# Work moved between four engines at the border of attention and experts in an eight-core transformer kernel

## The chip, the cores and the metric

The kernel runs on the eight cores of one Trainium2 chip, each core on its own sequence with the same program; the cores don't exchange data. The metric is the device time of the slowest core in microseconds (us). A core has TensorE (PE, matmuls), VectorE (DVE), ScalarE (ACT), GpSimd (POOL) and the DMA queues (here mostly SyncE's, SP). The engines run their own instruction streams in order and meet at semaphores.

## The reference

Each core computes two transformer layers on 1024 tokens of 256 channels. The first layer has linear attention and two feed-forward parts and lies wholly ahead of the change. The second is softmax attention with 16 heads, then a mixture of 8 experts, each half with a residual:

```python
x = x + attention(layernorm(x))          # q, k, v by a latent of 64; softmax; out-projection Wo, bias bo
n = layernorm(x)
weights = routing(n @ Wr)                # [tokens, 8]: sigmoid, zone, exp, top 2 as a fallback, normalised
gate, up = n @ Wg[e], n @ Wu[e]          # 8 experts, 256 -> 256
h = silu(gate) * up
x = x + sum_e weights[:, e] * (h @ Wd[e])
```

## The kernel before, in words

**Precision.** Weights and activations are split into a high and a low part of 16 bits, and a product is made of three matmuls (high x high, high x low, low x high; `split_product`, L1104). So an activation needs a high part (a copy to 16 bits) and a low part (the difference) before it can be multiplied: for the normalised tokens these are `xT_his` (L884) and `xT_los` (L1534), for an expert's hidden values `hmoe_hi` (ACT, L1069) and POOL's loop at L859 to L865, whose instruction stands at L864.

**Tiling.** Tokens are handled in two halves of 512 (i = 0, 1). In the experts, `GATE_ORDER` numbers 32 units j, each one expert e, one half i and one block m of 128 hidden channels: j = 0 to 3 are experts 0 and 1 on the first half, j = 4 to 7 the same on the second half, then four for each further expert. A unit is: on PE `gate_up(j)` (L1442; 12 matmuls of 512 columns into two banks, which alternate with j), on ACT `silu_of(j)` (L1063), on DVE `hidden(j)` (L1810; silu times the up product, the instruction at L1814), on ACT `hmoe_hi(j)`, on POOL the low part. `gate_up(j)` waits for `hidden(j - 2)` (its banks), `silu_of(j)` for the low part of unit j - 4 (its slot). The product with Wd, `down(e)` (L1479), needs all low parts of its expert and the banks that DVE's `weigh(e - 1)` (L1906) has emptied.

**Attention.** Column products (PE, L1371), exponentials (ACT, L1054) and products with the values (PE, L1383) run in 64 bursts of four. `row_max` (DVE, L1745) makes row maxima ahead of them. ACT's `out_of_unit` (L1026) takes a finished unit of 8 bursts out of its bank. DVE turns it (`invert_sums`, L1773, L1777), it is scaled on POOL or, for the last, on DVE (`scale_outputs`, L572), and turned back (`turn_back`, L1785, L1788), which counts `att1_done`. `out_attention` (PE, L1388, L1393) projects it out, for the first half at bursts 58 and 59, for the second after the last values.

**Between attention and experts**, for each half: `residual3` (DVE, L1800, L1805, with the statistics at L1512), `norm_aggr`, the root on POOL (`rstds`, L749), `norm_apply` (DVE, L1526, L1531; four instructions), eight transposes on PE (`transposes`, L1120, L1126), high parts by ACT (L891), low parts by DVE (L1551), then `gate_up`. For the first half PE's transposes and ACT's two copies lie at burst 62 (`ROUTER_BURST`, L1058), inside the softmax. The order on each engine is written out by hand: PE at L1453 to L1477, ACT at L1077 to L1096, DVE at L1816 to L1838, POOL at L848 to L865. The second half's out-projection stands behind `gate_up(1)`, whose bank 6 is the output bank of the attention (`o_done`).

**Routing.** After `gate_up(5)` PE makes 48 small routing products; DVE then works through 28 steps in a chain (L1856 to L1902, some on ACT), with `hidden(6)` and `hidden(7)` between them; `hidden(8)` comes after the last.

**POOL** also splits the weights Wd (`down_weights`, L843) and, ahead of most of that, negates the first 512 keys of each of the four head groups (`negate_keys`, L837, L840). PE reads a negated group in `difference` alone, which runs for units of the first group.

Of the kernel before, what the change touches and what calls it, by code (L numbers as in the profile page):

```python
# [38 lines left out]
TT = TOKENS // P  # L39
NB = 512  # L40
IB = TOKENS // NB
KC = D // P
# [8 lines left out]
GROUPS, GH = 4, 4  # L51
# [7 lines left out]
UNITS = GROUPS * IB  # L59
# [25 lines left out]
ROUTER_BURST = 62  # L85
# [7 lines left out]
NORM_IN, NORM_FFN, NORM_EXPAND, NORM_PROJECT, NORM_ROUTER = range(5)  # L93
EPS_X, EPS_LN = 1e-5, 1e-6
T_LN1, T_FFN, T_EXPAND, T_PROJECT, T_ROUTER = range(5)
T_BANK = (4, 0, 0, 4, 0)
# [28 lines left out]
def build(nc, a, out):  # L125
# [3 lines left out]
    with ctx:  # L129
# [530 lines left out]
        def _(pool):  # L660
# [176 lines left out]
            def negate_keys(g):  # L837

                pool.wait_ge(k_loaded[g] if g else first_k_loaded, STACK_LOADED)
                pool.tensor_scalar(ks_negated[g], ks[:, g, :, 0:NB], -1.0, 1.0, ALU.mult, ALU.mult)\  # L840
                    .then_inc(k_negated, 1)
# [5 lines left out]

            for e in range(2):  # L848
                down_weights(split_d[e])
            for g in range(GROUPS):  # L850
                negate_keys(g)
            for e in range(2, EXPERTS):
                down_weights(split_d[e])
            for k in range(UNITS - 1):
# [1 line left out]
            for s in range(2):  # L856
                rstds(NORM_ROUTER, s, 0)

            for e in range(EXPERTS):  # L859
                for j in range(4 * e, 4 * e + 4):  # L860
                    of, i, m = GATE_ORDER[j]
                    at = slice(i * NB, (i + 1) * NB)
                    pool.wait_ge(hmoe_hi_done, j + 1)
                    pool.tensor_tensor(h_moe[1][:, of % 2, m, at], silu[:, j % 4, :],  # L864
                                       h_moe[0][:, of % 2, m, at], ALU.subtract).then_inc(hmoe_lo_done, 1)  # L865
# [3 lines left out]
        def _(act):  # L869
# [14 lines left out]
            def xT_his(n, i):  # L884

                at = slice(i * NB, (i + 1) * NB)
                for c in range(KC):
                    k = KC * i + c
                    if n not in gtmp:
                        act.wait_ge(xT_full, 4 * n + k + 1)  # L890
                        act.activation(xT[0][:, c, at], bank[T_BANK[n] + k][:], ACT.Copy).then_inc(xT_hi_done, 1)  # L891
                    elif c:

                        act.wait_ge(xT_full, 4 * n + k + 1)
                        for to in (xT[0][:, c, at], gtmp[n][:, k, :]):
                            act.activation(to, bank[T_BANK[n] + k][:], ACT.Identity, bias=beta[:, c:c + 1],
                                           scale=gamma[:, c:c + 1]).then_inc(last_affine, 1)
# [147 lines left out]
            for n in range(UNITS * BURSTS):  # L1045
                u, r = divmod(n, BURSTS)
                if r == BURSTS - 2 and u + 1 < UNITS:
                    maxima_to_rows(u + 1)
                for hh in range(GH):
                    tile = n * GH + hh  # L1050
                    act.wait_ge(cols_full, tile + 1)
                    if n >= 2 and hh == 0:
                        act.wait_ge(av_done, n - 1)
                    act.activation(probs[:, tile % P_SLOTS, :], col_bank((exp_done, tile + 1))[:], ACT.Exp,  # L1054
                                   scale=SCALE).then_inc(exp_done, 1)
                if r == 0 and u:
                    out_of_unit(u - 1)
                if n == ROUTER_BURST:  # L1058
                    xT_his(T_ROUTER, 0)
            out_of_unit(UNITS - 1)  # L1060

# [11 lines left out]
                act.activation(h_moe[0][:, e % 2, m, i * NB:(i + 1) * NB], silu[:, j % 4, :], ACT.Copy)\  # L1074
                    .then_inc(hmoe_hi_done, 1)

            for j in range(4):  # L1077
                silu_of(j)
                if j:
                    hmoe_hi(j - 1)  # L1080
            xT_his(T_ROUTER, 1)
            for j in range(4, 6):
                silu_of(j)
                hmoe_hi(j - 1)

# [15 lines left out]
        def _(pe):  # L1101
# [340 lines left out]
            def gate_up(j):  # L1442

                e, i, m = GATE_ORDER[j]
                if j >= 2:
                    pe.wait_ge(hmoe_done, j - 1)
                for w, at, sig in ((wg, 4, gate_full), (wu, 5, up_full)):
                    split_product(bank[at + 2 * (j % 2)][:],
                                  (lambda part, c: w[part][:, e, c, m * P:(m + 1) * P], KC),
                                  x_cols(i * NB, (i + 1) * NB),  # L1450
                                  lows(T_ROUTER, i) if j in (0, 4) else None).then_inc(sig, 1)
# [3 lines left out]
            pe.wait_ge(exp_done, UNITS * BURSTS * GH)  # L1455
            gate_up(0)

            pe.wait_ge(o_done, UNITS)
            gate_up(1)
            pe.wait_ge(att1_done, UNITS)  # L1460
            for tp in range(2, 4):
                for t in range(2):
                    out_attention(tp, t)
            for j in range(2, 4):
                gate_up(j)
            transposes(NORM_ROUTER, 1)
            for j in range(4, 6):
                gate_up(j)

            pe.wait_ge(x3_done, 1)  # L1470
# [33 lines left out]
        def _(dve):  # L1504
# [9 lines left out]
            def norm_aggr(n, s):  # L1514

                dve.wait_ge(bn_done, n * TT + (s + 1) * HT)
                carry_wait()
                for t in range(s * HT, (s + 1) * HT):
                    dve.bn_aggr(mv[:, t, :], bn[:, t, :]).then_inc(stats_done, 1)
# [6 lines left out]
            def norm_apply(n, s, src, dst, first=None):  # L1526

                dve.wait_ge(rstd_done, n * 2 + s + 1)
                for t in range(s * HT, (s + 1) * HT):
                    to = dst[:, t if first is None else t - s * HT, :]  # L1530
                    dve.tensor_scalar(to, src[:, t, :], mv[:, t, 0:1], rstd[:, t:t + 1],  # L1531
                                      ALU.subtract, ALU.mult).then_inc(norm_done, 1)

            def xT_los(n, i):  # L1534

                for c in range(KC):
                    k = KC * i + c
                    src = gtmp[n][:, k, :] if n in gtmp else bank[T_BANK[n] + k][:]
                    at = slice(i * NB, (i + 1) * NB)
                    if n not in gtmp:  # L1540
                        dve.wait_ge(xT_hi_done, 4 * (n - len(gtmp)) + k + 1)
                    elif c:
                        dve.wait_ge(last_affine, 2 * (IB * n + i + 1))
                    else:
                        dve.wait_ge(xT_full, 4 * n + k + 1)
                        dve.tensor_scalar(src, bank[T_BANK[n] + k][:], gamma[:, c:c + 1], beta[:, c:c + 1],
                                          ALU.mult, ALU.add).then_inc(first_affine, 1)
                        dve.wait_ge(first_affine, 2 * (IB * n + i) + 1)
                        dve.tensor_copy(xT[0][:, c, at], src).then_inc(first_affine, 1)
                        dve.wait_ge(first_affine, 2 * (IB * n + i) + 2)  # L1550
                    dve.tensor_tensor(xT[1][:, c, at], src, xT[0][:, c, at], ALU.subtract)\  # L1551
                       .then_inc(xT_lo_done, 1)
# [257 lines left out]
            def hidden(j):  # L1810

                dve.wait_ge(silu_done, j + 1)
                dve.wait_ge(up_full, j + 1)
                dve.tensor_tensor(silu[:, j % 4, :], silu[:, j % 4, :],  # L1814
                                  bank[5 + 2 * (j % 2)][:], ALU.mult).then_inc(hmoe_done, 1)
# [6 lines left out]
            norm_aggr(NORM_ROUTER, 0)  # L1822

            norm_apply(NORM_ROUTER, 0, x_tok, n_router, first=0)
            xT_los(T_ROUTER, 0)
            invert_sums(UNITS - 1)
            turn_back(UNITS - 1)
            hidden(0)
            residual3(2)
            hidden(1)  # L1830
            residual3(3)
            norm_aggr(NORM_ROUTER, 1)
            hidden(2)
            norm_apply(NORM_ROUTER, 1, x_tok, n_tok)
            hidden(3)
            xT_los(T_ROUTER, 1)
            hidden(4)
            hidden(5)  # L1838
            steps = 0
# [1 line left out]
            def step(instruction):  # L1841

                nonlocal steps
                steps += 1
                instruction.then_inc(route_step, 1)
                dve.wait_ge(route_step, steps)

            def per_expert(v):
                return v.unsqueeze(2).to_broadcast([P, TT, EXPERTS])
# [44 lines left out]

            step(dve.tensor_tensor(chosen, chosen, per_expert(none), ALU.mult))
            step(dve.tensor_scalar(rt1[:, 5], none, -1.0, 1.0, ALU.mult, ALU.add))
            step(dve.tensor_tensor(rt[:, 11], rt[:, 10], per_expert(rt1[:, 5]), ALU.mult))
            step(dve.tensor_tensor(rt[:, 11], rt[:, 11], chosen, ALU.add))
            step(dve.tensor_reduce(rt1[:, 2], rt[:, 11], AX_X, ALU.add))
# [17 lines left out]

            for e in range(2, EXPERTS):
                for j in range(4 * e, 4 * e + 4):
                    hidden(j)  # L1920
                    if j == 4 * 2 + 1:

                        weigh(0)
                weigh(e - 1)
# [62 lines left out]
```

## Time and profile before

| | us |
|---|---|
| median of 2 timed runs (lowest, highest) | 486.84 (484.29, 489.4) |
| the profiled execution's own time | 487.04 |
| its span on the slowest core (core 6) | 485.0 |
| spans of the eight cores | 475.9 to 485.0 |
| mean granted TensorE clock of the cores | 0.933 to 0.954 |
| busy share of core 6: PE, DVE, ACT, POOL | 86%, 70%, 55%, 34% |

### The profile page before, as it was taken

Reading aid. Unit: us, or ns where it says so; the run is one execution under the profiler, and the core shown is the slowest. Engines: PE = TensorE matmul, PEld = TensorE weight load, DVE = VectorE, ACT = ScalarE, POOL = GpSimd, SP = SyncE. Lnnn points to the kernel's source line nnn. Section 1 sums busy time; section 2 is a strip of 40 time slices with the busy share of each in tenths; the row PEclk is TensorE's granted clock in tenths of the full one; section 3 lists DMA queues with packets and bytes.
Section 4 is the critical chain, followed back from the end, with each engine's and each line's share of the span. In section 5 each row is a group of like instructions: output and inputs, shape, how many; then the busy total and the mean of one; then the engine's idle time right before and its main releaser. Section 6 shows DMA issues by size and latency. Waiting matters only on the chain.

```text
span 485.0 us, 6989 instructions; the slowest of 8 cores (475.9 to 485.0 us)
## 1 busy us (share of the span) xinstructions
PE 417.6 (86%) x2598; PEld 198.4 (41%) x2598; DVE 338.9 (70%) x675; ACT 267.0 (55%) x472; POOL 163.6 (34%) x169
## 2 busy tenths in 40 slices
PE   1697869969558889989989889899879999999997
PEld 1347636637324321212212222123444665566656
DVE  4753465854877899999999999966383863344335
ACT  1664246365263456888888888897624323322240
POOL 2998726991224300101011010154032223322240
PEclk9999879989658876999999999999998999999999
DMA  7894000000101133100010000000000000000002
GB/s 207 240 281 105 0 1 1 1 0 1 44 0 32 38 78 91 49 1 24 1 23 26 0 24 4 20 3 1 1 0 1 1 0 1 3 0 1 0 1 86
DMA packets 16595, 16.92 MB, mean 35 GB/s; under 512 B 2865, under 2 KB 15026, under 8 KB 16562
## 3 DMA queue, kind: packets, MB, share of 16 engines
q1 hardware_dynamic: 16406, 16.38, 12.3%
q8 instruction: 20, 0.33, 0.3%
q10 hardware_dynamic: 156, 0.11, 0.1%
q14 instruction: 13, 0.11, 0.1%
HBM read 12.16 MB, written 1.05 MB: 27 GB/s over the span
## 4 chain that ended last, share of the span: by engine, by line
PE 37%; DVE 36%; ACT 7%; POOL 6%; DMA 5%; SPq 4%; issue 4%; DVEq 0%; POOLq 0%; ACTq 0%
PE bank L1112 25%; DVE row_max L1745 24%; DMA q_stack<-in_L_ffn_Wu_dram 4%; ACT r L1054 4%; SPq L591 3%; DVE r L1531 3%; PE bank L1383 2%; DVE r L1652 2%; PE bank L1295 2%; PE bank L1371 2%; PE bank L1126 1%; POOL rstd L756 1%; PE bank L1393 1%; PE bank L1194 1%; POOL k_stack L796 1%
## 5 line engine op out<-in xcount | busy, mean ns | idle before, releaser
L1745 DVE TENSOR_REDUCE row_max<-bank 128x1 f32<-128x512 f32 x236 | 142.6, 680 | 1.9 <-PE bank L1295 1.7
L1054 ACT ACTIVATE r<-bank 128x512 f32<-128x512 f32 x256 | 131.2, 602 | 21.8 <-PE bank L1371 21.5
L1295 PE MATMUL bank<-k_stack,q_stack 64*128 64x512 f16 x256 | 83.7, 412 | 5.1 <-DMA k_stack<-r 1.6
L1371 PE MATMUL bank<-q_stack,k_stack 64*128 64x512 f16 x256 | 75.6, 390 | 12.7 <-ACT r L1054 8.4
L1383 PE MATMUL bank<-r 128*32 128x512 f32 x512 | 68.9, 610 | 2.3 <-ACT r L1054 1.3
L864 POOL TENSOR_TENSOR r<-r 128x512 f16<-128x512 f32 x32 | 37.5, 1174 | 78.9 <-ACT r L1074 78.9
L1067 ACT ACTIVATE r<-bank 128x512 f32<-128x512 f32 x32 | 19.0, 597 | 77.3 <-PE bank L1112 77.3
L1814 DVE TENSOR_TENSOR r<-r,bank 128x512 f32<-128x512 f32 x32 | 21.8, 685 | 46.5 <-PE bank L1112 45.2
L1371 PEld LDWEIGHTS bank<-q_stack,k_stack 64*128 64x128 f16 x256 | 18.2, 94 | 87.5 <-ACT r L1054 73.3
L1112 PE MATMUL bank<-xT,wg_hi 128*128 128x512 f16 x128 | 44.0, 385 | 1.4 <-DVE xT L1551 1.1
L1112 PE MATMUL bank<-xT,wu_hi 128*128 128x512 f16 x128 | 44.0, 385 | 0.0
L1112 PE MATMUL bank<-wd_hi,r 128*128 128x256 f16 x256 | 42.3, 273 | 0.0
L1126 PE MATMUL bank<-ident,r 128*128 128x128 f32 x72 | 14.3, 363 | 30.1 <-DVE r L1531 30.1
L1112 PE MATMUL bank<-wd_lo,r 128*128 128x256 f16 x128 | 34.9, 273 | 0.0
L1913 DVE SCALAR_TENSOR_TENSOR r<-bank,route,r 128x256 f32<-128x256 f32 x56 | 24.5, 479 | 12.9 <-PE bank L1112 12.9
L1295 PEld LDWEIGHTS bank<-k_stack,q_stack 64*128 64x128 f16 x256 | 19.5, 95 | 27.5 <-DVE row_max L1745 13.1
L1112 PEld LDWEIGHTS bank<-wd_hi,r 128*128 128x128 f16 x256 | 25.0, 98 | 4.4
L1126 PEld LDWEIGHTS bank<-ident,r 128*128 128x128 f32 x72 | 11.4, 187 | 34.1 <-DVE r L1531 18.9
L1112 PE MATMUL bank<-xT,wg_lo 128*128 128x512 f16 x64 | 24.6, 384 | 0.0
L1112 PE MATMUL bank<-xT,wu_lo 128*128 128x512 f16 x64 | 24.5, 383 | 0.0
L1216 PE MATMUL bank<-w_hi,r 128*128 128x256 f16 x128 | 23.3, 289 | 0.0
L1112 PE MATMUL bank<-xT,w_hi 128*128 128x512 f16 x64 | 21.2, 407 | 1.7 <-DVE xT L1551 1.6
(234 smaller groups left out, 692.5 us busy)
## 6 DMA issues: line engine op xcount, KB each, us to landing
k_stack<-in_L_ffn_Wg_dram SPq DMA_DIRECT2D x1, 2048.0 KB, 14.7
q_stack<-in_L_ffn_Wu_dram SPq DMA_DIRECT2D x1, 2048.0 KB, 21.7
q_stack<-r SPq DMA_DIRECT2D x18, 64.0 KB, 2.3
k_stack<-r SPq DMA_DIRECT2D x18, 64.0 KB, 2.2
x_tok<-in_L_attn_x_dram SPq DMA_DIRECT2D x4, 256.0 KB, 4.3
wd_hi<-in_L_attn_w_dram SPq DMA_DIRECT2D x1, 1024.0 KB, 11.7
wd_lo<-in_L_attn_w_dram SPq DMA_DIRECT2D x1, 1024.0 KB, 13.3
r<-in_L_ffn_Wd_dram SPq DMA_DIRECT2D x4, 256.0 KB, 2.8
```

The costliest lines, as they stand in the source:

```text
L864: pool.tensor_tensor(h_moe[1][:, of % 2, m, at], silu[:, j % 4, :], h_moe[0][:, of % 2, m, at], ALU.subtract).then_inc(hmoe_lo_done, 1)
L1054: act.activation(probs[:, tile % P_SLOTS, :], col_bank((exp_done, tile + 1))[:], ACT.Exp, scale=SCALE).then_inc(exp_done, 1)
L1067: act.activation(silu[:, j % 4, :], bank[4 + 2 * (j % 2)][:], ACT.Silu).then_inc(silu_done, 1)
L1112: last = pe.matmul(out_ap, stationary[0](ps, c), moving(pm, c), start=(k == 0), stop=(k == len(terms) - 1))
L1126: last = pe.transpose(bank[T_BANK[n] + KC * i + c][:, t * P:(t + 1) * P], (n_tok[:, HT * i + t] if normed is None else normed[:, t]) [:, c ...
L1216: last = pe.matmul(bank[n][:, t * D:(t + 1) * D], h_ff[ph][:, f, at:at + P], w2[pw][:, f, :], start=(f == 0 and ph == pw), stop=(f == FT - ...
L1295: return pe.matmul(bank[row_bank[n]][:], qs[rows, g, hh % PH, it * P:(it + 1) * P], keys[rows, hh % PH], start=first, stop=last)
L1371: pe.matmul(col_bank((exp_done, tile + 1))[:], ks[rows, g, hh % PH, jt * P:(jt + 1) * P], qs[rows, g, hh % PH, ib * NB:(ib + 1) * NB], sta ...
L1383: last = pe.matmul(bank[OUT_BANK][32 * hh:32 * hh + 32, :], v_aug[:, jt, GH * g + hh, :], probs[:, (n * GH + hh) % P_SLOTS, :], start=(jt ...
L1745: dve.tensor_reduce(row_max[:, u % 2, it, hh, jb:jb + 1], bank[row_bank[n]][:], AX_X, ALU.max)\
L1814: dve.tensor_tensor(silu[:, j % 4, :], silu[:, j % 4, :], bank[5 + 2 * (j % 2)][:], ALU.mult).then_inc(hmoe_done, 1)
L1913: dve.scalar_tensor_tensor(out=moe_acc[:, t, :], in0=bank[t // 2][:, (t % 2) * D:(t % 2 + 1) * D], scalar=route_w[:, t, e:e + 1], in1=(moe ...
```

## The change

On POOL the keys of the first group alone are negated, and before the first low part of the experts POOL waits until all eight pieces of the experts' normalisation are written. ACT no longer copies the first half's normalised tokens at burst 62; DVE does, between `norm_apply` and `xT_los`. ACT's copies of the second half come one unit earlier, after `silu_of(2)`. On PE the second out-projection comes after `gate_up(0)`, its wait for `att1_done` covers `o_done` too, `gate_up(1)` follows it, and the second half's transposes come between `gate_up(2)` and `gate_up(3)`. On DVE `hidden(1)` comes after the statistics of the second half, the normalisation ahead of `hidden(2)`, the low parts ahead of `hidden(3)`, and `hidden(8)` goes between two steps of the routing.

```diff
--- before.py
+++ after.py
@@ -847,8 +847,7 @@
 
             for e in range(2):
                 down_weights(split_d[e])
-            for g in range(GROUPS):
-                negate_keys(g)
+            negate_keys(0)
             for e in range(2, EXPERTS):
                 down_weights(split_d[e])
             for k in range(UNITS - 1):
@@ -856,6 +855,7 @@
             for s in range(2):
                 rstds(NORM_ROUTER, s, 0)
 
+            pool.wait_ge(norm_done, (NORM_ROUTER + 1) * TT)
             for e in range(EXPERTS):
                 for j in range(4 * e, 4 * e + 4):
                     of, i, m = GATE_ORDER[j]
@@ -1055,8 +1055,6 @@
                                    scale=SCALE).then_inc(exp_done, 1)
                 if r == 0 and u:
                     out_of_unit(u - 1)
-                if n == ROUTER_BURST:
-                    xT_his(T_ROUTER, 0)
             out_of_unit(UNITS - 1)
 
 
@@ -1074,12 +1072,12 @@
                 act.activation(h_moe[0][:, e % 2, m, i * NB:(i + 1) * NB], silu[:, j % 4, :], ACT.Copy)\
                     .then_inc(hmoe_hi_done, 1)
 
-            for j in range(4):
+            for j in range(3):
                 silu_of(j)
                 if j:
                     hmoe_hi(j - 1)
             xT_his(T_ROUTER, 1)
-            for j in range(4, 6):
+            for j in range(3, 6):
                 silu_of(j)
                 hmoe_hi(j - 1)
 
@@ -1455,16 +1453,16 @@
             pe.wait_ge(exp_done, UNITS * BURSTS * GH)
             gate_up(0)
 
-            pe.wait_ge(o_done, UNITS)
-            gate_up(1)
             pe.wait_ge(att1_done, UNITS)
             for tp in range(2, 4):
                 for t in range(2):
                     out_attention(tp, t)
-            for j in range(2, 4):
+
+            pe.wait_ge(o_done, UNITS)
+            for j in range(1, 3):
                 gate_up(j)
             transposes(NORM_ROUTER, 1)
-            for j in range(4, 6):
+            for j in range(3, 6):
                 gate_up(j)
 
             pe.wait_ge(x3_done, 1)
@@ -1822,18 +1820,22 @@
             norm_aggr(NORM_ROUTER, 0)
 
             norm_apply(NORM_ROUTER, 0, x_tok, n_router, first=0)
+            for c in range(KC):
+                k = 4 * T_ROUTER + c + 1
+                dve.wait_ge(xT_full, k)
+                dve.tensor_copy(xT[0][:, c, 0:NB], bank[T_BANK[T_ROUTER] + c][:]).then_inc(xT_hi_done, 1)
             xT_los(T_ROUTER, 0)
             invert_sums(UNITS - 1)
             turn_back(UNITS - 1)
             hidden(0)
             residual3(2)
-            hidden(1)
             residual3(3)
             norm_aggr(NORM_ROUTER, 1)
+            hidden(1)
+            norm_apply(NORM_ROUTER, 1, x_tok, n_tok)
             hidden(2)
-            norm_apply(NORM_ROUTER, 1, x_tok, n_tok)
+            xT_los(T_ROUTER, 1)
             hidden(3)
-            xT_los(T_ROUTER, 1)
             hidden(4)
             hidden(5)
             steps = 0
@@ -1894,6 +1896,7 @@
 
             step(dve.tensor_tensor(chosen, chosen, per_expert(none), ALU.mult))
             step(dve.tensor_scalar(rt1[:, 5], none, -1.0, 1.0, ALU.mult, ALU.add))
+            hidden(8)
             step(dve.tensor_tensor(rt[:, 11], rt[:, 10], per_expert(rt1[:, 5]), ALU.mult))
             step(dve.tensor_tensor(rt[:, 11], rt[:, 11], chosen, ALU.add))
             step(dve.tensor_reduce(rt1[:, 2], rt[:, 11], AX_X, ALU.add))
@@ -1917,7 +1920,8 @@
 
             for e in range(2, EXPERTS):
                 for j in range(4 * e, 4 * e + 4):
-                    hidden(j)
+                    if j > 8:
+                        hidden(j)
                     if j == 4 * 2 + 1:
 
                         weigh(0)
```

## Rows read from the trace of the kernel before

**Rows 1.** Chain that ended last, core 6: start us, us, what.
```profile
352.13 0.70 DVE x_tok L1805
...
354.20 0.61 DVE x_tok L1805
...
363.50 8.23 PE bank L1112 x72
...
387.71 93.85 PE bank L1112 x600
```
**Rows 2.** PE's waits from 328 us on: for whom, us in total, times, longest.
```profile
PE bank L1126 <- DVE r L1531: 2.3, 1, 2.3
PE bank L1383 <- ACT r L1054: 1.3, 1, 1.3
PE bank L1112 <- DVE xT L1551: 1.1, 1, 1.1
...
PE bank L1112 <- DVE r L1814: 0.4, 1, 0.4
```
**Rows 3.** Timeline of PE, first matmuls of stages: start us, us, engine, line, operation.
```profile
350.18 0.27 PE L1393 MATMUL bank<-wo_hi,r 128*128 128x256 f16 x1
...
353.68 0.38 PE L1112 MATMUL bank<-xT,wg_hi 128*128 128x512 f16 x1
...
356.27 0.38 PE L1112 MATMUL bank<-xT,wg_hi 128*128 128x512 f16 x1
...
361.34 1.09 PE L1126 MATMUL bank<-ident,r 128*128 128x128 f32 x8 [2.32 <-DVE r L1531]
...
367.77 0.38 PE L1112 MATMUL bank<-xT,wg_hi 128*128 128x512 f16 x1
...
371.57 0.38 PE L1112 MATMUL bank<-xT,wg_hi 128*128 128x512 f16 x1
```
**Rows 4.** Windows of core 6: length, busy us (instructions), PEclk, DMA share, GB/s.
```profile
364.00:365.00 1.00, 1.00 (x4) 0.41 (x3) 0.00 (x0) 0.00 (x0) 0.00 (x0) 0.50 0.00 0
...
368.00:369.00 1.00, 1.00 (x6) 0.47 (x5) 0.69 (x1) 0.00 (x0) 0.23 (x1) 1.00 0.00 0
```
**Rows 5.** Timeline of DVE and POOL: the normalisation of either half, POOL's low parts.
```profile
338.01 1.38 DVE L1531 TENSOR_SCALAR xT<-x_tok,mv,rstd 128x256 f32<-128x256 f32 x4 [1.42 <-POOL rstd L756]
...
357.40 3.88 DVE L1531 TENSOR_SCALAR r<-x_tok,mv,rstd 128x256 f32<-128x256 f32 x4 [0.18 <-POOL rstd L756]
...
357.33 3.48 POOL L864 TENSOR_TENSOR r<-r 128x512 f16<-128x512 f32 x3
```
**Rows 6.** Timeline of ACT and PE at the end of the softmax.
```profile
340.78 1.20 ACT L891 ACTIVATE xT<-bank 128x512 f16<-128x512 f32 x2
341.75 2.19 ACT L1054 ACTIVATE r<-bank 128x512 f32<-128x512 f32 x4
...
341.12 0.61 PE L1371 MATMUL bank<-q_stack,k_stack 64*128 64x512 f16 x4
```
**Rows 7.** DVE: the last turn-back (timeline), and an operation from a bank (groups).
```profile
348.04 0.71 DVE L1788 STREAM_TRANSPOSE r<-r 128x512 f16<-128x512 f16 x1
...
L1585 DVE TENSOR_SCALAR r<-bank 128x512 f32<-128x512 f32 x4 | 2.8, 691 | 2.4 <-PE bank L1112 2.4
```
**Rows 8.** Timeline of DVE and PE at the end of the routing.
```profile
384.65 0.23 DVE L1897 TENSOR_TENSOR route<-route,route_sums 128x64 f32<-128x64 f32 x1
...
386.96 1.28 DVE L1814 TENSOR_TENSOR r<-r,bank 128x512 f32<-128x512 f32 x2
...
384.58 0.38 PE L1112 MATMUL bank<-xT,wg_hi 128*128 128x512 f16 x1
```
**Rows 9.** Timeline of POOL: the last negation and the next instruction.
```profile
197.54 1.04 POOL L840 TENSOR_SCALAR w_lo<-k_stack 128x1024 f16<-128x1024 f16 x1 [6.29 <-DMA k_stack<-r]
204.81 0.61 POOL L845 CAST wd_hi<-r 128x512 f16<-128x512 f32 x1 [6.22 <-DMA r<-in_L_ffn_Wd_dram]
```
**Rows 10.** Windows as in rows 4, of core 4 and then of core 7.
```profile
355.00:360.00 5.00, 3.93 (x13) 1.43 (x11) 1.29 (x2) 2.02 (x4) 0.00 (x0) 0.66 0.01 3
...
355.00:360.00 5.00, 3.97 (x19) 1.86 (x20) 1.98 (x3) 1.76 (x4) 1.16 (x1) 1.00 0.01 3
```

## The prediction

> **What bounds the kernel now.** I read the chain that ended last first. Its pieces from 352 us on [rows 1] run from the residual of the second half (DVE, L1805) over its normalisation to matmuls at L1112. From 387.71 us one unbroken run of 600 matmuls lasts 93.85 us, almost to the end. So behind this point TensorE (PE) alone sets the time, and whatever makes PE reach the eighth gate-and-up product (j = 10) earlier comes off the whole time. Second view: whom PE waited for from 328 us on [rows 2]: once 1.3 us for the last exponentials, once 2.3 us for the normalisation L1531, once 1.1 us for the low parts L1551, once 0.4 us for a product of DVE (L1814). Third: the start times on PE [rows 3]. They are what the sum is made with, since the ends of matmuls are modelled. One gate-and-up product (12 matmuls) takes 356.27 - 353.68 = 2.59 us; the second out-projection (32 matmuls) 353.68 - 350.18 = 3.50; the product j = 4, from 363.50 [rows 1] to 367.77, 4.27; from there to j = 6 it is 371.57 - 367.77 = 3.80, one product and 1.21 us of routing products. The j = 4 product is slow since the granted clock is 0.50 (1.2 GHz) at 364 to 365 us and 1.00 (2.4 GHz) at 368 [rows 4]: it fell after PE's two waits of 2.3 and 1.1 us.
>
> Why PE waited 2.3 us: the four instructions of the normalisation took 3.88 us while POOL worked at three low parts (L864, 3.48 us at the same time); the same four for the first half took 1.38 us with POOL still [rows 5]. So 2.50 us of that step are contention between DVE and POOL.
>
> **The change part by part.** j = 0 begins two products ahead of the out-projection: 350.18 - 5.18 = 345.00.
>
> *ACT's copies of the first half to DVE.* ACT did both in 1.20 us, from 340.78, and went on at 341.75 with the last four exponentials (2.19 us). But their column products started only at 341.12 on PE [rows 6], and an exponential can't start before its product is out. The ends are thus 0 and 341.75 - 341.12 = 0.6 us, or 1.2 if PE's products too came earlier; I take 0.2, as a product has some 0.4 us to run and the order on PE stays. j = 0 starts at 344.8. The copies on DVE don't appear in this trace; the nearest row is an operation with one input from a bank, 691 ns [rows 7]. From 340.8, two copies and two low parts at 0.69 each end at 343.6, 1.2 us ahead of j = 0. At twice the copy's price they would end at 344.9 and cost 0.1; at half nothing changes. DVE then waits for ACT's last output anyway.
>
> *The out-projection ahead of j = 1.* PE now waits, behind j = 0, for DVE's last turn-back, and everything on PE's queue waits with it: out-projection, all later products. The turn-back began at 348.04 and took 0.71 [rows 7]; 0.2 earlier it ends at 348.55, and with 0.1 us of signal PE goes on at 348.65. j = 0 ends at 344.8 + 2.59 = 347.4. So a new PE wait of 1.25 us, between 1.15 and 1.4 by the signal's length; before, j = 1 covered it. The out-projection then ends at 352.15 instead of 353.68. Its first residual came 352.13 - 350.18 = 1.95 us behind the start [rows 1, 3], 0.2 more than its 1.75 us of matmuls. The second residual thus comes at 352.35; it came at 354.20, 3.20 us ahead of the normalisation's start at 357.40 [rows 1, 5], and with these 3.20 (statistics, POOL's root) the normalisation could start at 355.55.
>
> *j = 1 and its DVE product ahead of the normalisation.* j = 1 runs 352.15 to 354.75 on PE, its product on DVE from 354.95 to 355.65 (0.69 as for others). So the normalisation starts at 355.65; this placing costs 0.1.
>
> *POOL's low parts behind the normalisation.* POOL now waits for all eight pieces, so the four instructions should take 1.38 us (3.88 if the contention stays) and end at 357.05. On POOL the 32 low parts and nothing else are queued behind the wait, 1.16 us each. ACT's fifth silu waits for the first of them, which ends at 358.3, while j = 4 on PE comes at 360.9. The first DOWN product needs six, and as these are spaced by the silu functions, not by POOL, that lead is unchanged.
>
> *Transposes between j = 2 and j = 3.* j = 2 runs from 354.75 to 357.35, so the transposes find the normalisation done, by 0.3 us only. They take 1.0 and end at 358.35; j = 3 ends at 360.95. Copies and low parts of the second half took from 361.34 [rows 3] to 363.50, 2.16 us behind the transposes' start, so they are there at 359.5, 1.4 us early; ACT's two copies stand behind the silu of j = 2, at 356.8, before they are due. j = 4 starts without a wait at 360.95, and with no idle time before it at 2.4 GHz: 2.59 in place of 4.27. j = 5 and the routing: 360.95 + 2.59 + 3.80 = 367.35 is the start of j = 6, before 371.57. Gain so far 4.2 us: the waits of 361.34 - 358.86 = 2.48 (358.86 is the end of j = 3, begun at 356.27) and 363.50 - 362.36 = 1.14 (behind 1.02 us of transposes), the clock's 1.68, ACT's 0.2, less the new wait of 1.25.
>
> *hidden(8) inside the routing.* PE starts j = 9 at 384.58, is through at 387.17 and begins j = 10 at 387.71, behind the DVE product that began at 386.96, after the routing: 0.54 us idle [rows 1, 8]. In the new place, ahead of the step at 384.65, the product waits until j = 9's operands are there, 384.8, and ends at 385.5, long before 387.17. The 0.54 goes. What is late next: routing and the product j = 9 end 0.85 later, at 388.5, ahead of 389.8 where j = 11 wants it; the first weighing ends at 391.7, ahead of the second DOWN product at 392.3.
>
> *The three negations taken from POOL.* 1.04 us each (the last at 197.54); the next work on POOL waited 6.22 us for a DMA [rows 9], and SP's queue is not led by them. The cover is that DMA wait; without it the three cost up to 3.1 us of an engine that is idle here. Nothing, either way.
>
> **The sum.** 4.2 + 0.54, with the roundings 4.8 us. The profiled execution's own time is 487.04 us, 0.2 over the median of the two timed runs, 2.04 over its span: 487.04 - 4.8 = 482.3.
>
> **Rivals.**
>
> *The contention stays* (POOL's wait doesn't clear the four instructions). Then they end at 359.55, the transposes wait 2.2 us, and the gain is 2.6: 484.5. Against it stands the 1.38 with an idle POOL, which is what the wait makes; for it only that the 3.88 might have another cause. Chance 0.07.
>
> *The clock falls in the new wait.* The 1.25 us come 2.6 us behind the 1.3 us for the exponentials. Each low stretch would cost the 1.68 us of this case, or twice that: 484 to 485.6. Against: after 1.3 us alone the clock stayed, and after the much longer pair (2.3 + 1.1) it fell on core 4 (0.66 in five microseconds) but on core 7 not at all (1.00) [rows 10]. Chance 0.2. [...]
>
> *ACT's full 1.2 us come off,* since PE's last column products move up as well: 481.3. ACT's chain speaks for it, the products' start at 341.12 against. Chance 0.1.
>
> *Slower.* One wait, at 347.4 us, leaves PE at 1.2 GHz, and the out-projection and j = 1, j = 2 stretch; with them DVE's residual, the normalisation and the transposes come later, and PE waits anew before it is fast again. From 9.6 us of matmuls at half rate the 4.8 us are eaten; if all 18.7 us from 348.65 to 367.35 ran so, the time would be 482.3 + 18.7 = 501. Dense work after the wait at 363.5 had the clock back by 368 [rows 4], so this is unlikely: 0.05.
>
> **How the numbers follow.** The forecast has 0.58. Its own range, 481.3 to 483.5, is ACT's copies and the 0.3 us margin of the transposes. The clock and contention cases reach to 485.6. Cores whose clock did not fall before gain only 3.1, which the slowest core hardly is. The two timed runs of the kernel before lie 2.5 us to either side of their median, so a median of runs may be a microsecond or two off: 479.6 to 486.0 holds eight in ten. About 2% (9.7 us) is what a measurement of this kernel can tell from no change. Faster by more would need twice my sum: 0.06; slower by more needs the last rival at its worst: 0.02; within 2%: 0.92.
>
> **What would show it.** In the profile of the changed kernel: the four L1531 for the second half at about 1.4 us with POOL's L864 starting behind them; a PE wait of 1.25 us ahead of the second out-projection, and no wait above 0.3 us behind it; granted clock 1.00 from 349 us to the end; j = 10 without a wait for L1814; ACT's last exponentials 0.2 us earlier. Wrong: the four instructions above 2 us, a stretch at 0.50 behind the out-projection, a wait ahead of the transposes, or a time above 486.

## The result, and the profile after

The changed kernel takes 479.36 us (median of 11 runs, 477.32 to 493.37), the kernel before 485.57 us (median of 10, 483.46 to 489.4): a ratio of 0.9861, 95% interval 0.9828 to 0.9894, so 5 to 8 us less. The forecast was 482.3, its range 479.6 to 486.0; the time lies just under the range. (The highest run was disturbed on one die; this ratio and those below leave such runs out.)

The profiled execution took 479.81 us; the slowest core is core 5, with 478.1 us. The lines of the code have moved by two (L1529 is what was L1531, L1391 was L1393). Its chain, start us, us, what:

```profile
339.69 2.07 ACT r L1054 x4
...
341.80 1.11 PE bank L1381 x8
...
345.85 0.72 DVE r L1786
...
346.62 3.67 PE bank L1391 x32
350.29 5.18 PE bank L1110 x24
355.47 0.87 PE bank L1124 x8
```

And the same view from 356 us on:

```profile
356.34 118.25 PE bank L1110 x780
```

In [rows 1] the chain went through the residual and came to its unbroken matmuls at 387.71; now residual and normalisation are not in it, and PE runs without a gap from the second out-projection to 474.59, almost the end. Whom PE waited for from 320 us on:

```profile
PE bank L1391 <- DVE r L1786: 1.1, 1, 1.1
PE bank L1381 <- ACT r L1054: 0.9, 1, 0.9
```

The waits for L1531, L1551 and L1814 of [rows 2] are gone, one of 1.1 us for the turn-back has come. DVE and POOL around the normalisation, and DVE's copies of the first half (timeline):

```profile
338.93 1.29 DVE L1826 CAST xT<-bank 128x512 f16<-128x512 f32 x2 [1.39 <-PE bank L1124]
...
353.62 1.38 DVE L1529 TENSOR_SCALAR r<-x_tok,mv,rstd 128x256 f32<-128x256 f32 x4
...
355.08 2.28 POOL L864 TENSOR_TENSOR r<-r 128x512 f16<-128x512 f32 x2 [1.50 <-DVE r L1529]
```

The four instructions take 1.38 us instead of 3.88 [rows 5], and POOL starts behind them. PE's stages, by the starts of their first matmuls: j = 0, the out-projection, transposes, j = 4, j = 6:

```profile
342.80 0.39 PE L1110 MATMUL bank<-xT,wg_hi 128*128 128x512 f16 x1
...
346.62 0.28 PE L1391 MATMUL bank<-wo_hi,r 128*128 128x256 f16 x1 [1.05 <-DVE r L1786]
...
355.30 1.04 PE L1124 MATMUL bank<-ident,r 128*128 128x128 f32 x8
...
358.77 0.38 PE L1110 MATMUL bank<-xT,wg_hi 128*128 128x512 f16 x1
...
365.16 0.38 PE L1110 MATMUL bank<-xT,wg_hi 128*128 128x512 f16 x1
```

The granted clock of core 5 from 340 to 370 us (windows: length, busy us of PE, PEld, DVE, ACT, POOL, then the clock, DMA share, GB/s) is 1.00, and so it is on the other seven:

```profile
340.00:370.00 30.00, 28.01 (x199) 14.62 (x192) 17.31 (x42) 14.43 (x25) 8.12 (x8) 1.00 0.00 1
```

Three stretches make a measure that hardly scatters, as every core runs the same program: from the first matmul of the first out-projection to j = 0 (A), from there to j = 6 (B), and from there to the end of the core's span (C). All eight cores of one profile each, us; the last column is where A begins:

| kernel | A | B | C | start of A |
|---|---|---|---|---|
| before | 15.6 | 24.9 (3 cores), 26.6 (5) | 113.4 to 113.5 | 321.9 to 329.4 |
| changed | 15.3 | 22.35 | 112.9 to 113.3 | 322.0 to 327.5 |
| negations back | 15.3 | 22.35 | 112.9 to 113.4 | 319.9 to 328.4 |
| one negation alone | 15.6 | 24.9 to 27.4 | 113.4 to 113.7 | 322.2 to 327.6 |
| wait alone | 15.6 | 22.4 | 113.4 to 113.9 | 320.9 to 327.1 |
| no wait | 15.3 | 23.9 | 112.9 to 113.3 | 320.6 to 326.5 |
| old order | 15.3 | 22.4 | 112.9 to 113.4 | 321.0 to 325.6 |
| two halves | 15.3 | 21.1 | 112.9 to 113.3 | 321.2 to 326.0 |
| copies alone | 15.3 | 24.9 to 27.4 | 113.4 to 113.9 | 322.5 to 326.7 |
| hidden(8) alone | 15.6 | 24.9 to 26.6 | 112.9 to 113.4 | 321.4 to 327.2 |

For the slowest core of either profile (6 before, 5 after): A 15.63 to 15.29, B 26.58 to 22.36, C 113.45 to 112.94, together 5.1 us less. The spans differ by 6.9 us: the other 1.85 us lie ahead of A, which begins at 329.36 and 327.51; there nothing changed but three instructions of POOL. My theory: the gain is these 5 us, 4.2 of them carried by POOL's wait; what is beyond is scatter of the earlier stages. The rivals: the negations cost something in the attention; the new orders on PE carry the gain.

### The profile page after: what moved, and what is told of

It is laid out like the page before. It is cut to its first block, busy times and chain, and to the rows that moved or that the text cites. A ratio compares the mean times of both kernels' runs of the same rounds, so it can differ in the third digit from the quotient of the medians.

```text
span 478.1 us, 6987 instructions; the slowest of 8 cores (472.6 to 478.1 us)
## 1 busy us (share of the span) xinstructions
PE 415.0 (87%) x2598; PEld 196.8 (41%) x2598; DVE 338.4 (71%) x677; ACT 266.2 (56%) x470; POOL 160.5 (34%) x166
## 3 DMA queue, kind: packets, MB, share of 16 engines
HBM read 12.16 MB, written 1.05 MB: 28 GB/s over the span
## 4 chain that ended last, share of the span: by engine, by line
PE 42%; DVE 33%; ACT 6%; POOL 5%; DMA 5%; SPq 4%; issue 4%; DVEq 0%; ACTq 0%; POOLq 0%
PE bank L1110 30%; DVE row_max L1743 24%; DMA q_stack<-in_L_ffn_Wu_dram 4%; ACT r L1054 3%; SPq L591 3%; PE bank L1381 2%; PE bank L1293 2%; DVE r L1650 2%; DVE r L1529 2%; PE bank L1369 2%; PE bank L1391 2%; PE bank L1124 1%; POOL k_stack L796 1%; POOL x_tok L791 1%; PE bank L1214 1%
## 5 line engine op out<-in xcount | busy, mean ns | idle before, releaser
L845 POOL CAST wd_hi<-r 128x512 f16<-128x512 f32 x4 | 2.4, 609 | 81.7 <-DMA r<-in_L_ffn_Wd_dram 81.7
```

## The experiments

The first four ran beside 21 runs of the kernel before (median 485.04 us), the last four beside 14 others (median 483.74); each ratio is to its own set. Times of different sets are therefore compared by the stretches.

**Negations put back,** in the changed kernel:

```diff
-            negate_keys(0)
+            for g in range(GROUPS):
+                negate_keys(g)
```

> The changed kernel with the negations of the key groups 1 to 3 put back on POOL; nothing else differs. My theory: all of the gain lies between the gate-and-up products j = 0 and j = 10, where the profile of the slowest core shows 5.1 us; what the medians show beyond that (6.2 us) is scatter between cores and runs in the stages before, so this kernel takes what the changed one takes, a ratio to the kernel before of 0.984 to 0.989, and the first matmul of the first out-projection starts at a mean over the eight cores of 325 us, plus or minus 1, as in both profiles. Rival: the negations cost time in the attention, and with them back 1 to 2 us of the gain are lost: a ratio of 0.990 or more, the first out-projection 1 to 2 us later on the mean core.

479.31 us (6 runs), ratio 0.9887 (0.9847 to 0.9927), beside 479.36 for the changed kernel; A begins at 324.0 us on the mean core, in the changed kernel at 325.2, before at 324.8. No cost of the negations shows. The traces say why: POOL's next work (L845) waits for a DMA with the three negations (6.22 us on core 6 of the kernel before) and without them (45.5 us on core 5 of the changed kernel), and from its start to A it is 124.2 to 124.7 us on each of the 80 cores of the table.

**One negation alone:** the kernel before with the same edit the other way round.

> The kernel before with the three negations taken out and nothing else changed. My theory: no difference, a ratio of 0.998 to 1.002. Rival: they cost 1 to 2 us of the attention, a ratio of 0.996 to 0.998 or lower, with the first out-projection earlier on the mean core by as much.

484.62 us (12 runs), ratio 0.9988 (0.9959 to 1.0017); A begins at 324.2 us on the mean core. That is the same answer from the other side, though the interval alone would still admit some 2 us. This kernel also shows what the clock does in the old order. Core 0 and core 3, in one window each:

```profile
338.00:370.00 32.00, 28.61 (x204) 16.34 (x203) 19.71 (x42) 14.51 (x24) 8.28 (x9) 1.00 0.00 1
...
338.00:370.00 32.00, 28.22 (x181) 14.78 (x182) 17.18 (x34) 12.07 (x20) 8.12 (x8) 0.89 0.00 1
```

Behind the same first wait of 2.3 us core 0 kept 1.00 and made B in 24.9 us; core 3 fell to 0.50 during the transposes, right behind that wait, and needed 27.4.

**POOL's wait alone,** in the kernel before:

```diff
             for s in range(2):
                 rstds(NORM_ROUTER, s, 0)
 
+            pool.wait_ge(norm_done, (NORM_ROUTER + 1) * TT)
```

> The kernel before with POOL's wait for the normalisation ahead of the experts' low parts, and nothing else of the change. My theory: the contention carries the gain. The four instructions of the second half's normalisation take 1.4 us instead of 3.9, PE's wait of 2.3 us ahead of the transposes goes, the wait of 1.1 us for the low parts stays, and this wait alone doesn't bring the clock down. From the start of j = 0 to that of j = 6 it is 22.4 us instead of 26.6 (22.4 in the changed kernel too), so the time falls by 4.2 us, a ratio of 0.990 to 0.993, and the new order on PE is worth nothing by itself, as its new wait replaces the wait for the low parts. Rival: the order on PE carries the gain; then the normalisation gets shorter, but PE waits for the low parts longer or the clock falls all the same, and the time falls by under 2 us, a ratio above 0.996.

480.53 us (8 runs), ratio 0.9914 (0.9874 to 0.9953), B 22.4 us on all cores. DVE and POOL (timeline of core 0), and PE's waits:

```profile
355.08 1.38 DVE L1532 TENSOR_SCALAR r<-x_tok,mv,rstd 128x256 f32<-128x256 f32 x4 [0.17 <-POOL rstd L756]
...
356.54 3.38 POOL L865 TENSOR_TENSOR r<-r 128x512 f16<-128x512 f32 x3 [1.50 <-DVE r L1532]
```

```profile
PE bank L1113 <- DVE xT L1552: 1.1, 1, 1.1
...
PE bank L1113 <- DVE r L1815: 0.4, 1, 0.4
```

One line brings all of B's gain: the wait of 2.3 us and the lost clock go together, the 1.1 us for the low parts stay.

**The changed kernel without POOL's wait** (that line removed).

> The changed kernel without POOL's wait. My theory: in the new order only one or two low parts are ready while the normalisation runs, so the contention is smaller than before: its four instructions take 2.0 to 2.7 us instead of 1.4, PE waits 0.7 to 1.2 us ahead of the transposes, the clock stays, and the time is 0.7 to 1.2 us above the changed kernel's, a ratio to the kernel before of 0.987 to 0.991. Rival, as the prediction priced it: the contention is back in full, the four take 3.9 us, PE waits 2.2 us, and the time is 2.2 to 4 us above the changed kernel's, a ratio of 0.991 to 0.995.

480.77 us (8 runs), ratio 0.9907 (0.9876 to 0.9939), B 23.9 us, 1.5 us longer than with the wait: between the two expectations. POOL and DVE (timeline of core 5):

```profile
352.54 1.16 POOL L863 TENSOR_TENSOR r<-r 128x512 f16<-128x512 f32 x1
354.38 1.15 POOL L863 TENSOR_TENSOR r<-r 128x512 f16<-128x512 f32 x1 [0.69 <-ACT r L1071]
```

```profile
352.60 3.08 DVE L1528 TENSOR_SCALAR r<-x_tok,mv,rstd 128x256 f32<-128x256 f32 x4
```

Two low parts are ready there, as my theory had it, but they cost the four instructions 1.7 us, not 0.6 to 1.3, and PE waits 1.3 us ahead of its transposes. The clock stays.

**Old order:** the changed kernel with the orders of before around the second half; on PE

```diff
             gate_up(0)
 
+            pe.wait_ge(o_done, UNITS)
+            gate_up(1)
             pe.wait_ge(att1_done, UNITS)
...
-            pe.wait_ge(o_done, UNITS)
-            for j in range(1, 3):
+            for j in range(2, 4):
                 gate_up(j)
             transposes(NORM_ROUTER, 1)
-            for j in range(3, 6):
+            for j in range(4, 6):
```

and likewise on DVE and ACT.

> The changed kernel with the orders of before around the second half put back on PE (out-projection behind j = 1, transposes behind j = 3), on DVE (j = 1, 2 and 3 between the steps) and on ACT (its copies behind the silu of j = 3); POOL's wait, DVE's copies of the first half, the product j = 8 inside the routing and the single negation stay. My theory: the new orders are worth nothing beside the wait, because PE's 1.05 us wait for the turn-back replaces the 1.07 us wait for the low parts. From the start of j = 0 to that of j = 6 it is 22.4 us as in the changed kernel (22.36), no clock falls, and the time is within 0.3 us of the changed kernel's, 479 to 480. Rival: the orders carry a part of the gain; then the stretch is 1 us longer or more, or the clock falls on some core.

479.5 us (7 runs), ratio 0.991 (0.988 to 0.9939). The ratio lies above the changed kernel's 0.9861, but it is to the faster median of this set, and the intervals overlap; B is 22.40 us on all cores, beside 22.36. PE waits once in B:

```profile
PE bank L1110 <- DVE xT L1549: 1.1, 1, 1.1
```

The new orders trade one wait of 1.1 us for another.

**Two halves:** the changed kernel with j = 1 and j = 3 cut between their gate and up products (`gate_up` takes the halves to run as an argument):

```diff
             gate_up(0)
 
+            pe.wait_ge(o_done, UNITS)
+            gate_up(1, (0,))
             pe.wait_ge(att1_done, UNITS)
             for tp in range(2, 4):
                 for t in range(2):
                     out_attention(tp, t)
 
-            pe.wait_ge(o_done, UNITS)
-            for j in range(1, 3):
-                gate_up(j)
+            gate_up(1, (1,))
+            gate_up(2)
+            gate_up(3, (0,))
             transposes(NORM_ROUTER, 1)
-            for j in range(3, 6):
+            gate_up(3, (1,))
+            for j in range(4, 6):
                 gate_up(j)
```

> The changed kernel with the gate-and-up products j = 1 and j = 3 cut in two on PE: the gate half of j = 1 runs ahead of the second out-projection and its up half behind it, the gate half of j = 3 ahead of the second half's transposes and its up half behind them. My theory: PE waits because it has nothing else to do there, and 1.3 us of its own work in either place covers both waits: the wait for the turn-back goes (1.05 us), none comes ahead of j = 4, and from the start of j = 0 to that of j = 6 it is 21.2 to 21.4 us instead of 22.36, the time 1.0 us lower, near 478.4. Rival: the chain on DVE behind the out-projection sets the pace; then the wait only moves to the transposes or to the low parts, and the stretch stays at 22.1 us or more.

477.15 us (6 runs), ratio 0.9853 (0.9818 to 0.9887), B 21.1 us on all cores, 1.2 less than in the changed kernel. The only waits of PE from 326 us on lie ahead of j = 0:

```profile
PE bank L1381 <- ACT r L1054: 0.9, 1, 0.9
PE bank L1391 <- issue: 0.8, 1, 0.8
```

By B it is the fastest version here; by its ratio alone it can't be told from the changed kernel. The mean span of its cores, 472.8 us over six runs beside 475.2 for the changed kernel, points the same way as B.

**Copies alone:** the kernel before with DVE's two copies of the first half in place of ACT's.

> The kernel before with the first half's copies on DVE instead of ACT, nothing else. My theory: ACT's last exponentials end 0.3 us earlier, as in the changed kernel, and the stretch from the first matmul of the first out-projection to j = 0 falls from 15.63 to 15.29 us, no other stretch changes (24.9 to 27.4 us from j = 0 to j = 6, by the clock). Rival: all of ACT's 1.2 us come off, 14.4 to 14.6 us.

One run, 484.77 us; with the scatter of single runs only the stretches can tell. A is 15.29 us on all eight cores, as in the changed kernel, and B and C keep their old lengths. ACT's last exponentials (timeline of core 1) wait for PE's column products first:

```profile
338.85 2.06 ACT L1054 ACTIVATE r<-bank 128x512 f32<-128x512 f32 x4 [0.54 <-PE bank L1369]
```

**hidden(8) alone,** in the kernel before; the later call is left out for j = 8.

```diff
+            hidden(8)
             step(dve.tensor_tensor(rt[:, 11], rt[:, 10], per_expert(rt1[:, 5]), ALU.mult))
```

> The kernel before with the DVE product j = 8 inside the routing, nothing else. My theory: PE's wait of 0.54 us ahead of j = 10 goes, and the stretch from j = 6 to the end of the span falls from 113.45 to 112.9 us on every core. Rival: routing ends later, and the first weighing or the second DOWN product waits instead: 113.3 us or more.

One run, 483.37 us. C falls to 112.9 or 113.0 us on six cores (112.9 to 113.4 on all), from 113.4 to 113.5 before. The wait ahead of j = 10 goes on all eight cores, and no other wait of PE takes its place; why C is longer on two cores stays open.

## Why the prediction missed, step by step

*The base of the sum failed.* The mechanism held; the term that was mis-sized is the time from which the gain was taken. The step "the profiled execution's own time is 487.04 us, 0.2 over the median of the two timed runs" took a late execution for a typical one. The median of 10 runs is 485.57, of 21 in the first set of experiments 485.04, of 14 in the second 483.74. The excess stands ahead of the change: core 6 began A at 329.36 us, the latest of the 80 cores in the ten profiles of the table (319.9 to 329.4). As it is 124.2 to 124.7 us from POOL's first instruction at L845 to A on every core, this spread is made in the first 205 us. Late cores tend to show a lower granted clock ahead of A, as these rows of the profile before show over the first 320 us, first for core 4, which began A at 322.15, then for core 6:

```profile
0.00:320.00 320.00, 262.06 (x1626) 108.41 (x1626) 258.96 (x505) 211.61 (x373) 119.18 (x125) 0.94 0.19 49
...
0.00:320.00 320.00, 262.91 (x1586) 110.90 (x1586) 253.38 (x496) 204.51 (x358) 114.44 (x117) 0.90 0.18 49
```

Over the 80 cores the two go together only in part (correlation -0.64), so what else makes a core late stays open. Two timed runs said little about it: their median, 486.84, was as high. The three other profiles with the old B stretch (one negation, copies, hidden(8)) have slowest cores of 482.5, 482.8 and 481.5 us, against 485.0. From 485.04, less the 5.1 us of the stretches, it would be 479.9; 479.36 was measured. The range reached 2.7 us below the forecast. The base alone was 1.5 us above the median of 10 and 2.0 above that of 21, the gain 0.3 larger than forecast; the rest of the 2.9 us is within the scatter of the medians.

That the gain is 5 us, and not the 6.2 us between the medians, the spans of all cores confirm: in the 35 runs of the kernel before in the two sets the slowest core takes 482.7 us on average and the mean core 479.5, in eleven runs of the changed kernel 477.7 and 475.2, so 5.0 and 4.3 us less. By the stretches it is 5.1 for the slowest core and 4.4 for the mean core.

*The terms.* ACT's copies: 0.2 forecast, 0.34 measured. The last exponentials start 0.2 us earlier, as argued, and also take 2.07 instead of 2.19 us. The rival of 1.2 us is refuted by the copies alone. The new PE wait: 1.25 forecast; between starts 346.62 - (342.80 + 2.59) = 1.23. The normalisation: 1.38 forecast and measured. The margin ahead of the transposes held, and they took 0.9 rather than 1.0 us; the low parts behind them were there 0.9 us ahead of j = 4, not 1.4, which cost nothing. B came out at 22.36, where the prediction had 367.35 - 344.8 = 22.55. hidden(8): 0.54 forecast, 0.5 measured. The negations: nothing, as far as the runs can tell. So 4.8 us forecast and 5.1 measured on the slowest core.

*What the sum didn't say.* It set the gains of PE's new order (1.14) beside its cost (1.25) without drawing that the order is worth nothing; the wait on POOL alone makes the change in B. And a core gains 3.4 us (clock kept before: 0.34 + 2.53 + 0.53) to 5.9 (B of 27.4 before). In the 32 cores of the four kernels with the old B stretch, 9 kept the clock, 18 made B in 25.8 to 26.6 us and 5 in 27.3 to 27.4. The prediction knew of the first two cases; the third adds to the gain where it falls on a late core.

*The rivals.* "The contention stays" did not happen, and its price of 2.2 us belonged to the old order: without the wait the new order loses 1.5. "The clock falls in the new wait" did not happen on any of 24 cores of the three kernels that have it in full (changed, negations back, no wait). Waits of 0.94 and 1.05 us, with matmuls between them, did not cost the clock here; a wait of 2.3 us and one of 0.65 to 1.07 behind it did on 23 of 32 cores. The Trainium skill, "TensorE: Matmul & The Clock Gate" (section "HAM oscillation — how this bites in real kernels"), tells of a kernel that loses the clock at each wait for a DMA, waits of some 3 to 5 us. This case agrees that waits of PE can cost the clock, and shows that a shorter one than those can. The slower case hung on the same fall.

## What to carry to other kernels

Before an execution's own time is the base of a sum, compare where its slowest core enters the changed stage with the other cores of the profile: a late entry is not part of what the change acts on. Contention between DVE and POOL shows as one group of instructions with two durations (1.38 and 3.88 us here), and a semaphore that delays the engine with slack can be worth more than reordering the one that is the bound. A wait on PE that can't be removed can be filled with half of a product it has anyway: two cut products took out 1.2 us, where moving whole ones only moved the wait.

## What the runs showed of the hardware

Each low part of POOL held up one of DVE's four normalisation instructions. The first of the four beside a low part (kernel without POOL's wait; the low part began at 352.54 and took 1.16 us), and one with POOL still (changed kernel):

```profile
352.60 1.24 DVE L1528 TENSOR_SCALAR r<-x_tok,mv,rstd 128x256 f32<-128x256 f32 x1
...
353.62 0.41 DVE L1529 TENSOR_SCALAR r<-x_tok,mv,rstd 128x256 f32<-128x256 f32 x1
```

The instruction ended at 353.84, 0.15 us behind the low part. So it was with all five that ran beside one, two here and three in the kernel before, on every core. Two low parts thus lengthened the four by 1.7 us, three by 2.5, some 0.83 us each; POOL lost little, its three took 3.48 us beside DVE and 3.38 in the kernel with the wait alone. The Trainium skill, "SBUF — State Buffer" (section "SBUF: two separate sides"), says of a GpSimd instruction and a DVE instruction in a two-port mode, or with two inputs in SBUF, that the one that starts first holds the shared ports for its whole instruction and the other stands still. The trace agrees: the DVE instruction ends only behind the low part (in which mode it runs, no run here shows). It loses less than the 1.16 us of the low part, since it ends 0.15 us behind it and not its full 0.41.

The same program, with a PE wait of 2.3 us and a shorter one of 0.65 to 1.07 behind it, keeps the full clock on some cores and loses it on others: 24.9 to 27.4 us for the same stretch. Without the long wait the eight cores of each of the other six kernels agree within 0.05 us.
